# The first stage of an adaLN block (causal attention, mixture of experts) on 8 cores, rewritten: loads, mask, and who normalises the keys

## The chip, the cores and the metric

One Trainium2 chip, all 8 NeuronCores, one launch. Every core runs the same program on its own rows; no core talks to another. The metric is device time in microseconds (us) of the slowest core. Engines are named as the profile names them: PE (TensorE), ACT (ScalarE), DVE (VectorE), POOL (GpSimd), SP (the queue that only issues transfers).

## What is computed

x is 2 x 2048 x 128, float32. The reference, cut:

```python
mod = (silu(c) @ wmod).reshape(2, 6, 1, -1)            # sa, ca, ga, sb, cb, gb
ga, gb = sign(ga) * max(|ga|, 0.25), sign(gb) * max(|gb|, 0.25)
h = layernorm(x) * (1 + ca) + sa
x = x + ga * causal_attention(h, Wk, Wq, Wv)           # one head of 128
h = layernorm(x) * (1 + cb) + sb
x = x + gb * moe(h)          # sigmoid gate, top 2 of 8 experts (128-512-128, gelu) + 0.1 * shared expert
```

## The kernel before

**Tiling.** Four cores share a batch. The 2048 rows are dealt out in four groups of 512; in each group a core owns every fourth row, so it has four query tiles of 128 rows (own tile of group 0, 1, 3, 2 in this order, `ORDER`) and attends with them to 1, 2, 4 and 3 groups of 512 keys: 10 chunks of scores, 128x512 each. The keys of a group are permuted on the host so that the core's own rows come first in each group of 512.

**Order.** Every engine runs its own list, in order, written out in `TENSOR_STEPS`, `SCALAR_STEPS` and `VECTOR_STEPS` (step:number). An engine that waits holds all that stands behind it in its list. Three stages follow each other:

1. Prologue (to about 25 us). Keys arrive by group (L279). DVE takes statistics of each of 16 tiles (`stats`, L768; `moments`, L775). For each group ACT guesses the inverse root with Ln and Exp (`guess`, L607, L609) and DVE refines it (`newton1` to `newton3`, L784, L788, L792) and forms the shift (`shift`, L799), all on 128x4. ACT then normalises three of the four tiles of the group (`norm_act`, L615), DVE the fourth (`norm_dve`, L804). PE turns the group (`xT_mm`, L378), ACT copies it out (`xT_out`, L658). Beside this run silu of c, the modulation (`mods_mm`, L407: 2 vectors from the first part of wmod, 4 from the second), the product of Wq and Wk (`score_w_mm`, L415), the query shift (`shift_mm`, L422), the gates on POOL (`gates`, L323 to L335), the gated value weights (`ga_mm`, `value_g`, L758, L761), the row that the shift adds to the residual (`row_mm`, `row`, L432, L765).
2. Attention (to about 52 us). `q_mm`/`q_out` (L447, L826), scores (`s_mm`, L469) over a mask put into the same bank by a matmul (`mask_mm`, L460), maxima on DVE (`max`, L834), exponentials on ACT (`exp`, L624), turned (`pT_mm`, `pT_out`), times the keys (`pv_mm`, L485), out (`oT`, `attended_mm`, L495), `x1` (L860), its layernorm (`stats2`, `newton1:4` to `7` on 128x1), `xn2` (L804), turned (`h2T`, L501), split in a high and a low part (`h2_hi` L988, `h2_lo` L993), gate logits (L506, L997).
3. Experts (from `up_mm:0` at about 54 us). Nine slots, up and down, each product made of three matmuls of high and low parts (L383 to L385). The first slot's up product runs in two halves, `up_mm:0` for tiles 0 and 1 and `up_mm:1` for tiles 2 and 3. The weights are split by POOL, slot by slot: a cast (L343) and a subtraction (L345), both 128x1024 and both reading and writing SBUF. Eight slots are split ahead, the ninth when slot 0 is done.

**Queues.** SP issues the four key groups, the own rows (256 KB, `x_own`), then the nine expert slots (512 KB each, three buffers). ACT issues cols, the first part of wmod and all of wqkv. POOL issues the second part of wmod and the mask (256 KB, L315), waits for the mask (L317), then does the gates, two splits, adds the shift row to the own rows (L354) and goes on with six splits.

Of the kernel before, what the change touches and what calls it, by code (L numbers as in the profile page):

```python
# [6 lines left out]
ALU = mybir.AluOpType  # L7
ACT = mybir.ActivationFunctionType
# [28 lines left out]
class Steps:  # L37
# [16 lines left out]
    mods_mm:0 mods_mm:1 score_w_mm:0 xT_mm:0 mask_mm:0 shift_mm:0 xT_mm:1 ga_mm:0 q_mm:0 q_mm:1 row_mm:0  # L54
    mask_mm:2 s_mm:0 xT_mm:2 s_mm:1 xT_mm:3 pT_mm:0 s_mm:2 q_mm:2 q_mm:3 pv_mm:0 s_mm:3 s_mm:4 pT_mm:1 s_mm:5
# [7 lines left out]
    silu_exp:0 guess:0 guess:1 norm_act:0 mods_out:0 norm_act:1 guess:2 xT_out:0 guess:3 xT_out:1 norm_act:2  # L63
    norm_act:3 exp:0 xT_out:2 xT_out:3 pT_out:0 oT:0 exp:1 exp:2 pT_out:1 pT_out:2 exp:3 exp:4 exp:5 pT_out:3
# [5 lines left out]
    stats:0 stats:1 stats:2 silu:0 stats:3 stats:4 moments:0 stats:5 stats:6 stats:7 silu:1 newton1:0 newton2:0  # L70
    stats:8 stats:9 newton3:0 silu:2 stats:10 moments:1 stats:11 shift:0 stats:12 mods:0 newton1:1 stats:13
    newton2:1 newton3:1 shift:1 norm_dve:0 stats:14 moments:2 score_w:0 norm_dve:1 stats:15 moments:3 newton1:2
    q_bias:0 newton2:2 newton1:3 newton3:2 newton2:3 shift:2 value_g:0 q_out:0 newton3:3 q_out:1 shift:3
    norm_dve:2 norm_dve:3 max:0 row:0 max:1 q_out:2 row_sum:0 max:2 neg_max:1 row_sum:1 max:3 max:4 q_out:3
# [19 lines left out]
def adaln_attention_moe(nc, keys, own, mask, cols, wqkv, wmod, experts, out):  # L94
# [30 lines left out]
    COL_GATE_B, COL_C = COL_GATE + E, COL_GATE + 2 * E  # L125
    NCOLS = cols.shape[1]
# [7 lines left out]
    with ExitStack() as ctx:  # L134
# [11 lines left out]
        mask_sb = sb("mask_sb", [P, GROUP])  # L146
# [18 lines left out]
        x_own = sb("x_own", [P, OWN])  # L165
# [65 lines left out]
        xn_act, xn_dve, xT_mm, xT_ready = sem("xn_act"), sem("xn_dve"), sem("xT_mm"), sem("xT_ready")  # L231
# [40 lines left out]
        def _(sync):  # L272
# [26 lines left out]
        def _(pool):  # L299
# [6 lines left out]
            nc.gpsimd.memset(eps[:, :], LN_EPS)  # L306
# [3 lines left out]
            pool.dma_start(wmod_sb[:, wmod_cols(2, 4)], wmod[:, wmod_cols(2, 4)]).then_inc(wmod_in[1], 16)  # L310
# [64 lines left out]
        def _(pe):  # L375
# [58 lines left out]
            def x_T(g):  # L434
# [3 lines left out]
                pe.wait_ge(xn_dve, g + 1)  # L438
# [157 lines left out]
        def _(act):  # L596
# [3 lines left out]
            act.dma_start(wqkv_sb[:, :], wqkv).then_inc(wqkv_in, 16)  # L600
# [10 lines left out]
            def normalise(g):  # L611
                act.wait_ge(rstd_ready, g + 1)
                for t in range(ON_ACT):
                    at = group_cols(g, 1, t)
                    last = nc.scalar.activation(xn[:, at], xn[:, at], ACT.Identity, bias=ln_work[:, g, SHIFT, t:t + 1],  # L615
# [26 lines left out]
            for step, n in STEPS:  # L642
# [64 lines left out]
        def _(dve):  # L707
# [24 lines left out]

            def first_mods():
# [121 lines left out]
            def attended(p):  # L855
                wait_own("row_inv", p)
                if p == 0:
# [3 lines left out]
                                               scalar=row_inv[:, p:p + 1], in1=x_own[:, tile_cols(p)], op0=ALU.mult,  # L861
# [77 lines left out]
            for step, n in STEPS:  # L939
                if step == "silu":  # L940
                    silu_of_c(n)
                elif step == "mods":
# [9 lines left out]
                elif step == "stats":  # L952
# [3 lines left out]
                    tile_stats(g, t, xn[:, group_cols(g, 1, t)])  # L956
# [11 lines left out]
                elif step == "norm_dve":  # L968
                    normalise_keys(n)
# [125 lines left out]
```

## Time and profile before

| what | before |
|---|---|
| time, median of 3 runs | 118.89 us (118.19 to 119.57) |
| span of the profiled execution, slowest core (core 2) | 118.2 us |
| spans of the 8 cores | 114.7 to 118.2 us |
| busy: PE, DVE, ACT, POOL | 96.8, 84.5, 67.4, 49.9 us |
| chain that ended last | PE 56%, DVE 16%, issue 11%, DMA 7%, ACT 5% |

The span of the profiled execution is 0.7 us under the median of the runs and equal to the lowest of them. A busy share says how much of the span an engine worked; what an edit is worth is read from the stage in which it lies, from the wait that ends last there. The chain of work that ended last is followed back from the last instruction.

### The profile page before, as it was taken

To read this page: it belongs to the slowest core of one execution; us is meant where nothing else is said; L and a number is where in the kernel's file an instruction comes from. 1 tells how busy PE (TensorE), PEld (TensorE's weight loads), DVE (VectorE), ACT (ScalarE), POOL (GpSimd) and SP (SyncE) were. 2 spreads that over 40 slices of the span, in tenths; PEclk is the share of its full clock that TensorE was granted. 3 is DMA by queue.
4 is the path that set the end of the run, shared out by engine and by line. 5 is a ranking of instruction groups with operands and counts; after the bars stand their busy time and mean duration, and the time that the engine had idled before them with its cause. 6 is when DMAs were issued, how large, how long until landed. Compare 5 with 4: busy or idle time off the path is not lost.

```text
span 118.2 us, 2099 instructions; the slowest of 8 cores (114.7 to 118.2 us)
## 1 busy us (share of the span) xinstructions
PE 96.8 (82%) x459; PEld 76.8 (65%) x459; DVE 84.5 (72%) x218; ACT 67.4 (57%) x138; POOL 49.9 (42%) x48
## 2 busy tenths in 40 slices
PE   0006893889999999959899998999997999999680
PEld 0006772257669789939688885778885888888470
DVE  0257779942475289775409999999837999989992
ACT  0334653183338949343179967392959898989000
POOL 5200589759999999000000075000003627096600
PEclk9999999999999999995557999999999999999999
DMA  1999930550434450000000000001894000000002
GB/s 27 208 261 314 329 139 3 175 177 3 144 93 143 161 177 0 8 0 0 0 0 0 0 0 3 8 0 40 188 310 178 0 0 6 0 0 6 0 0 89
DMA packets 4076, 9.42 MB, mean 80 GB/s; under 512 B 600, under 2 KB 1112, under 8 KB 4064
## 3 DMA queue, kind: packets, MB, share of 16 engines
q1 hardware_dynamic: 3472, 8.41, 23.2%
q0 software_dynamic: 160, 0.52, 1.5%
q10 hardware_dynamic: 432, 0.36, 1.3%
q8 instruction: 4, 0.07, 0.2%
q14 instruction: 8, 0.07, 0.1%
HBM read 9.01 MB, written 0.28 MB: 79 GB/s over the span
## 4 chain that ended last, share of the span: by engine, by line
PE 56%; DVE 16%; issue 11%; DMA 7%; ACT 5%; SPq 1%; DVEq 1%; ACTq 0%
PE bank L383 14%; PE bank L385 12%; PE bank L384 12%; PE bank L469 8%; DMA xn<-keys 7%; PE bank L378 5%; DVE ln_work L792 4%; DVE a_lo L921 4%; PE bank L485 2%; ACT probs L679 2%; PE bank L506 2%; DVE xn L936 1%; DVE pick L881 1%; SPq L279 1%; ACT xn L615 1%
## 5 line engine op out<-in xcount | busy, mean ns | idle before, releaser
L921 DVE TENSOR_TENSOR a_lo<-probs,a_hi 128x512 fp32r<-128x512 f32 x36 | 28.4, 818 | 0.3
L679 ACT ACTIVATE probs<-bank,cols_sb 128x512 f32<-128x512 f32 x36 | 24.1, 689 | 7.3 <-PE bank L385 4.8
L362 POOL TENSOR_TENSOR xn<-xn 128x512 f32<-128x512 f32 x6 | 10.9, 1824 | 26.1 <-DVE xn L936 25.8
L345 POOL TENSOR_TENSOR w_lo<-raw,w_hi 128x1024 fp32r<-128x1024 f32 x9 | 21.3, 2364 | 1.3
L343 POOL CAST w_hi<-raw 128x1024 fp32r<-128x1024 f32 x9 | 9.6, 1070 | 21.6 <-PE bank L385 21.5
L383 PE MATMUL bank<-a_hi,w_hi 128*128 128x512 f32 (+1 forms) x40 | 15.3, 382 | 2.5 <-DVE a_lo L921 1.6
L383 PE MATMUL bank<-h_hi,w_hi 128*128 128x512 f32 (+1 forms) x40 | 16.7, 417 | 0.3 <-ACT probs L679 0.3
L384 PE MATMUL bank<-h_lo,w_hi 128*128 128x512 f32 (+1 forms) x40 | 16.2, 404 | 0.0
L385 PE MATMUL bank<-h_hi,w_lo 128*128 128x512 f32 (+1 forms) x40 | 16.2, 404 | 0.0
L913 DVE CAST a_hi<-probs 128x512 fp32r<-128x512 f32 x18 | 11.2, 625 | 6.6 <-ACT probs L679 6.6
L384 PE MATMUL bank<-a_lo,w_hi 128*128 128x512 f32 (+1 forms) x40 | 14.8, 370 | 0.0
L385 PE MATMUL bank<-a_hi,w_lo 128*128 128x512 f32 (+1 forms) x40 | 14.7, 368 | 0.0
L469 PE MATMUL bank<-xT,queries 128*128 128x512 f32 x20 | 12.4, 722 | 0.0
L687 ACT CAST a_hi<-probs 128x512 fp32r<-128x512 f32 x18 | 11.1, 618 | 0.8
L383 PEld LDWEIGHTS bank<-a_hi,w_hi 128*128 128x128 f32 x40 | 7.5, 188 | 5.5 <-issue 4.2
L407 PE MATMUL bank<-silu,wmod_sb 128*128 128x1 f32 x12 | 2.7, 351 | 10.0 <-DVE silu L728 10.0
L383 PEld LDWEIGHTS bank<-h_hi,w_hi 128*128 128x128 f32 x40 | 8.8, 221 | 2.0 <-issue 0.6
L834 DVE TENSOR_REDUCE chunk_max<-bank 128x1 f32<-128x512 f32 x9 | 6.0, 686 | 5.7 <-PE bank L469 5.7
L485 PE MATMUL bank<-probsT,xn 128*128 128x128 f32 x80 | 9.9, 275 | 0.0
L385 PEld LDWEIGHTS bank<-h_hi,w_lo 128*128 128x128 f32 x40 | 8.8, 219 | 1.5
L384 PEld LDWEIGHTS bank<-h_lo,w_hi 128*128 128x128 f32 x40 | 8.8, 220 | 1.4
L485 PEld LDWEIGHTS bank<-probsT,xn 128*128 128x128 f32 x80 | 9.4, 192 | 0.0
(119 smaller groups left out, 159.2 us busy)
## 6 DMA issues: line engine op xcount, KB each, us to landing
raw<-experts SPq DMA_DIRECT2D x9, 512.0 KB, 3.9
probsT<-route_scratch SPq DMA_DIRECT2D x8, 256.0 KB, 7.4
xn<-keys SPq DMA_DIRECT2D x4, 256.0 KB, 6.4
wmod_sb<-wmod POOLq DMA_DIRECT2D x1, 256.0 KB, 8.0
x_own<-own SPq DMA_DIRECT2D x1, 256.0 KB, 9.6
mask_sb<-mask POOLq DMA_DIRECT2D x1, 256.0 KB, 8.7
out<-xT SPq DMA_DIRECT2D x2, 128.0 KB, 1.8
wqkv_sb<-wqkv ACTq DMA_DIRECT2D x1, 192.0 KB, 7.3
```

The costliest lines, as they stand in the source:

```text
L343: nc.gpsimd.tensor_copy(w_hi[:, s % SPLIT, :], raw[:, s % RAW, :]).then_inc(w_hi_done, 1)
L345: nc.gpsimd.tensor_tensor(w_lo[:, s % SPLIT, :], raw[:, s % RAW, :], w_hi[:, s % SPLIT, :].bitcast(F32), ALU.subtract).then_inc(w_ready, 1)
L362: nc.gpsimd.tensor_tensor(acc[:, :], acc[:, :], yw[:, u % 2, :], ALU.add).then_inc(acc_ready, 1)
L383: nc.tensor.matmul(dst, w_hi_part, m_hi, start=start, stop=False)
L384: nc.tensor.matmul(dst, w_hi_part, m_lo, start=False, stop=False)
L385: return nc.tensor.matmul(dst, w_lo_part, m_hi, start=False, stop=stop)
L469: nc.tensor.matmul(dst, queries[:, tile_cols(p)], xT[:, group_cols(k)], start=not masked, stop=True).then_inc(score_done, 1)
L485: mm = nc.tensor.matmul(pv_ps, xn[:, at], probsT[:, p % 2, at], start=first and t == 0, stop=last and t == TPG - 1)
L679: nc.scalar.activation(a_sb[:, u % 2, at], bank[UP_BANK[f]][:, :], ACT.Gelu, bias=cols_sb[:, COL_BU + u * FC + f:COL_BU + u * FC + f + 1]) ...
L687: nc.scalar.copy(a_hi[:, u % 2, at], a_sb[:, u % 2, at]).then_inc(a_hi_act, 1)
L913: nc.vector.tensor_copy(a_hi[:, u % 2, at], a_sb[:, u % 2, at]).then_inc(a_hi_dve, 1)
L921: nc.vector.tensor_tensor(a_lo[:, u % 2, at], a_sb[:, u % 2, at], a_hi[:, u % 2, at].bitcast(F32), ALU.subtract).then_inc(a_lo_done, 1)
```

## The change

- The keys land in a buffer of their own, `xk`, and are normalised from there into `xn`. The own rows are read from it (tile 0 of each group), so the transfer of `own` goes. The sum with the shift row goes to a new `residual`.
- The mask is no longer loaded. POOL makes `ahead` (column minus row) with an iota, and DVE makes each of the four 128x128 tiles of `mask_r` from it and a column of cols (`seen:0` to `seen:3`).
- The second part of wmod leaves POOL's queue, and the value third of wqkv leaves ACT's; both stand on SP's queue behind the keys, ahead of the experts.
- ACT runs one Exp on a constant ahead of everything that waits for data.
- POOL normalises the fourth tile of each key group in the place of DVE. Its list: `normalise(0)`, `normalise(1)`, the gates, `normalise(2)`, `normalise(3)`, one split, the residual, seven splits.
- Newton's steps on 128x1 (the norms of the attention's result) become `tensor_scalar` with pointer scalars; on 128x4 they stay `scalar_tensor_tensor`.
- The three lists are put in another order up to `q_out:3` (DVE), `oT:0` (ACT) and `q_mm:2` (PE). Behind that they are unchanged.

```diff
 TENSOR_STEPS = """
-    mods_mm:0 mods_mm:1 score_w_mm:0 xT_mm:0 mask_mm:0 shift_mm:0 xT_mm:1 ga_mm:0 q_mm:0 q_mm:1 row_mm:0
-    mask_mm:2 s_mm:0 xT_mm:2 s_mm:1 xT_mm:3 pT_mm:0 s_mm:2 q_mm:2 q_mm:3 pv_mm:0 s_mm:3 s_mm:4 pT_mm:1 s_mm:5
+    mods_mm:0 score_w_mm:0 shift_mm:0 mask_mm:0 xT_mm:0 q_mm:0 s_mm:0 xT_mm:1 mods_mm:1 q_mm:1 mask_mm:2 s_mm:1
+    s_mm:2 pT_mm:0 xT_mm:2 ga_mm:0 xT_mm:3 row_mm:0 q_mm:2 q_mm:3 pv_mm:0 s_mm:3 s_mm:4 pT_mm:1 s_mm:5
...
 SCALAR_STEPS = """
+    silu_exp:0 guess:0 norm_act:0 guess:1 xT_out:0 norm_act:1 guess:2 xT_out:1 exp:0 mods_out:0 norm_act:2 guess:3
+    xT_out:2 pT_out:0 norm_act:3 xT_out:3 oT:0 exp:1 exp:2 pT_out:1 pT_out:2 exp:3 exp:4 exp:5 pT_out:3
...
 VECTOR_STEPS = """
+    stats:0 stats:1 stats:2 stats:3 silu:0 moments:0 silu:1 silu:2 stats:4 stats:5 newton1:0 newton2:0 newton3:0
+    shift:0 seen:0 seen:1 seen:2 seen:3 mods:0 score_w:0 stats:6 stats:7 moments:1 q_bias:0 stats:8
+    stats:9 newton1:1 newton2:1 newton3:1 shift:1 q_out:0 stats:10 stats:11 moments:2 max:0 stats:12
+    q_out:1 stats:13 newton1:2 newton2:2 newton3:2 shift:2 max:1 stats:14 stats:15 moments:3 max:2
+    neg_max:1 value_g:0 newton1:3 newton2:3 newton3:3 shift:3 row:0 q_out:2 row_sum:0
...
-                sync.dma_start(xn[:, group_cols(g)], keys[g]).then_inc(keys_in[g], 16)
-            sync.dma_start(x_own[:, :], own).then_inc(own_in, 16)
+                sync.dma_start(xk[:, group_cols(g)], keys[g]).then_inc(keys_in[g], 16)
+            sync.dma_start(wmod_sb[:, wmod_cols(2, 4)], wmod[:, wmod_cols(2, 4)]).then_inc(wmod_in[1], 16)
+            sync.dma_start(wqkv_sb[:, 2 * P:3 * P], wqkv[:, 2 * P:3 * P]).then_inc(wqkv_in[1], 16)
...
-            pool.dma_start(mask_sb[:, :], mask).then_inc(mask_in, 16)
-            pool.wait_ge(mask_in, 16)
-            nc.gpsimd.tensor_copy(mask_r[:, :], mask_sb[:, :]).then_inc(mask_ready, 1)
...
+            def normalise(g):
+                pool.wait_ge(rstd_ready, g + 1)
+                for t in range(ON_ACT, TPG):
+                    at = group_cols(g, 1, t)
+                    last = nc.gpsimd.tensor_scalar(xn[:, at], xk[:, at], ln_work[:, g, RSTD, t:t + 1],
+                                                   ln_work[:, g, SHIFT, t:t + 1], ALU.mult, ALU.add)
+                last.then_inc(xn_pool, 1)
+
+            normalise(0)
+            normalise(1)
             gates()
+            normalise(2)
+            normalise(3)
...
-            for s in range(2):
-                split_expert(s)
-
-            pool.wait_ge(own_in, 16)
+            split_expert(0)
             pool.wait_ge(row_ready, 1)
...
+            act.wait_ge(eps_ready, 1)
+            nc.scalar.activation(exp_first[:, :], eps[:, :], ACT.Exp)
...
+            def seen(t):
+
+                if t == 0:
+                    dve.wait_ge(cols_in, 16)
+                    dve.wait_ge(ahead_ready, 1)
+                nc.vector.tensor_scalar(mask_r[:, tile_cols(t)], ahead[:, :], cols_sb[:, COL_SEEN + t:COL_SEEN + t + 1],
+                                        MASKED, ALU.is_gt, ALU.mult).then_inc(mask_ready, 1)
...
+                if tiles == 1:
+                    if step == 1:
+                        dve.wait_ge(guess_ready, norm + 1)
+                        done = nc.vector.tensor_scalar(work, guess, guess, -0.5, ALU.mult, ALU.mult)
+                    elif step == 2:
+                        wait_own("newton", norm, 1)
+                        done = nc.vector.tensor_scalar(work, moments[:, norm, 0:1, 1], LN_EPS, work, ALU.add, ALU.mult)
+                    else:
+                        wait_own("newton", norm, 2)
+                        done = nc.vector.tensor_scalar(rstd, work, 1.5, guess, ALU.add, ALU.mult)
+                    count_of["newton", norm, step] = signal(done)
+                    return
```

## Rows read from the trace of the kernel before

**Rows 1.** Timeline of DVE, core 2: start, duration (us), line, operation, count [idle before].
```profile
7.24 0.29 DVE L768 BATCH_NORM_STATS2 stats<-xn 128x6 f32<-128x128 f32 x1 [0.42 <-DMA xn<-keys]
8.61 0.16 DVE L784 SCALAR_TENSOR_TENSOR ln_work<-ln_work 128x4 f32<-128x4 f32 x1 [0.17 <-ACT ln_work L609]
8.88 0.16 DVE L788 SCALAR_TENSOR_TENSOR ln_work<-moments,ln_work 128x4 f32<-128x4 f32 x1
10.40 0.14 DVE L799 SCALAR_TENSOR_TENSOR ln_work<-moments,ln_work 128x4 f32<-128x4 f32 x1
20.61 0.40 DVE L826 TENSOR_SCALAR queries<-bank,q_scale 128x128 f32<-128x128 f32 x1
20.93 2.19 DVE L792 SCALAR_TENSOR_TENSOR ln_work<-ln_work 128x4 f32<-128x4 f32 x1
23.36 0.15 DVE L799 SCALAR_TENSOR_TENSOR ln_work<-moments,ln_work 128x4 f32<-128x4 f32 x1
23.43 0.59 DVE L804 TENSOR_SCALAR xn<-xn,moments,ln_work 128x128 f32<-128x128 f32 x2
```
**Rows 2.** Timeline of POOL, core 2: of eight splits the first and the last, the residual between.
```profile
16.09 1.04 POOL L343 CAST w_hi<-raw 128x1024 fp32r<-128x1024 f32 x1
20.75 2.35 POOL L345 TENSOR_TENSOR w_lo<-raw,w_hi 128x1024 fp32r<-128x1024 f32 x1
24.96 1.27 POOL L354 TENSOR_TENSOR x_own<-x_own,shift_row 128x512 f32<-128x512 f32 x1 [1.86 <-DVE shift_row L765]
44.77 2.37 POOL L345 TENSOR_TENSOR w_lo<-raw,w_hi 128x1024 fp32r<-128x1024 f32 x1
```
**Rows 3.** Timeline of PE, core 2.
```profile
9.97 2.69 PE L407 MATMUL bank<-silu,wmod_sb 128*128 128x1 f32 x12 [9.97 <-DVE silu L728]
21.15 2.05 PE L469 MATMUL bank<-xT,queries 128*128 128x512 f32 x2
26.61 1.06 PE L378 MATMUL bank<-ident,xn 128*128 128x128 f32 x4
31.05 1.88 PE L469 MATMUL bank<-xT,queries 128*128 128x512 f32 x4
```
**Rows 4.** Timeline of ACT, core 2.
```profile
4.86 1.28 ACT L645 ACT_TABLE_LOAD   x1 [4.86 <-DMA cols_sb<-cols]
13.39 1.26 ACT L615 ACTIVATE xn<-xn,ln_work 128x128 f32<-128x128 f32 x3 [0.48 <-DVE ln_work L799]
15.05 0.59 ACT L658 COPY xT<-bank 128x512 f32<-128x512 f32 x1
```
**Rows 5.** Core 0: the normalisation of an attended tile on DVE, POOL's last split.
```profile
45.27 2.21 DVE L804 TENSOR_SCALAR xn<-x,moments,ln_work 128x128 f32<-128x128 f32 x1
45.03 2.36 POOL L345 TENSOR_TENSOR w_lo<-raw,w_hi 128x1024 fp32r<-128x1024 f32 x1
```
**Rows 6.** Windows of 3 us, core 2: busy of PE, PEld, DVE, ACT, POOL; granted clock; DMA share; GB/s.
```profile
51.00:54.00 3.00, 1.78 (x9) 1.44 (x9) 2.40 (x12) 1.34 (x5) 0.00 (x0) 0.88 0.00 0
54.00:57.00 3.00, 3.00 (x15) 3.00 (x16) 1.03 (x6) 0.30 (x2) 0.00 (x0) 0.50 0.00 0
```
**Rows 7.** First expert matmul on core 2 and core 7, then ACT's table load before the gelus.
```profile
54.25 0.56 PE L383 MATMUL bank<-h_hi,w_hi 128*128 128x256 f32 x1
53.50 0.36 PE L383 MATMUL bank<-h_hi,w_hi 128*128 128x256 f32 x1
59.92 1.28 ACT L679 ACT_TABLE_LOAD   x1 [0.48 <-PE bank L385]
57.41 1.28 ACT L679 ACT_TABLE_LOAD   x1 [0.33 <-PE bank L385]
```
**Rows 8.** Core 1: scores 3 and 4, POOL's last split, the first expert matmul.
```profile
27.75 1.88 PE L469 MATMUL bank<-xT,queries 128*128 128x512 f32 x4
44.21 2.35 POOL L345 TENSOR_TENSOR w_lo<-raw,w_hi 128x1024 fp32r<-128x1024 f32 x1
52.41 0.56 PE L383 MATMUL bank<-h_hi,w_hi 128*128 128x256 f32 x1
```

More of the change, by code:

```diff
@@ L69 @@
 VECTOR_STEPS = """
[L70 to L74, printed above, removed]
+    stats:0 stats:1 stats:2 stats:3 silu:0 moments:0 silu:1 silu:2 stats:4 stats:5 newton1:0 newton2:0 newton3:0
[3 more added lines that the diff above has]
+    neg_max:1 value_g:0 newton1:3 newton2:3 newton3:3 shift:3 row:0 q_out:2 row_sum:0
+    row_sum:1 max:3 max:4 q_out:3
     row_inv:0 max:5 max:6 neg_max:2 row_inv:1 x1:0 stats2:0 max:7 moments2:0 max:8 max:9 x1:1 neg_max:3 stats2:1
@@ L91, with adaln_attention_moe @@
 WEIGHED = ((), (), (0,), (), (), (1, 2), (3, 4), (5,), (6,))
-def adaln_attention_moe(nc, keys, own, mask, cols, wqkv, wmod, experts, out):
+def adaln_attention_moe(nc, keys, cols, wqkv, wmod, experts, out):
     D = P
@@ L145, in adaln_attention_moe @@
         eps = sb("eps", [P, 1])
-        mask_sb = sb("mask_sb", [P, GROUP])
+        ahead = sb("ahead", [P, P])
+        exp_first = sb("exp_first", [P, 1])
         mask_r = sb("mask_r", [P, GROUP], F32R)
@@ L614, in normalise @@
                     at = group_cols(g, 1, t)
[L615 removed]
+                    last = nc.scalar.activation(xn[:, at], xk[:, at], ACT.Identity, bias=ln_work[:, g, SHIFT, t:t + 1],
                                                 scale=ln_work[:, g, RSTD, t:t + 1])
@@ L941, in _ @@
                     silu_of_c(n)
+                elif step == "seen":
+                    seen(n)
                 elif step == "mods":
@@ L1034, in given @@
         return nc.dram_tensor(name, shape, F32, kind="ExternalInput").ap()
-    adaln_attention_moe(nc, given("keys", GROUPS, P, GROUP), given("own", P, OWN), given("mask", P, GROUP),
-                        given("cols", P, n_cols), given("wqkv", P, 3 * P), given("wmod", P, 6 * P),
+    adaln_attention_moe(nc, given("keys", GROUPS, P, GROUP), given("cols", P, n_cols), given("wqkv", P, 3 * P), given("wmod", P, 6 * P),
                         given("experts", P, slots, 2 * f),
@@ L1043, in visible @@
 def visible(core):
-    i, j = np.arange(P)[:, None], np.arange(P)[None, :]
-    tiles = [np.where((j < i) | ((j == i) & (r <= core)), 0.0, MASKED) for r in remainders(core)]
-    return np.concatenate(tiles, axis=1).astype(np.float32)
+    return np.broadcast_to(np.asarray([0.0 if r <= core else -1.0 for r in remainders(core)], np.float32), (P, SHARE))
 def remainders(core):
@@ L1081 @@
         keys = tiles[:, remainders(share)].transpose(0, 2, 1, 3).reshape(GROUPS, P, GROUP)
-        own = tiles[list(ORDER), share].transpose(1, 0, 2).reshape(P, OWN)
-        cols = np.concatenate([bu.reshape(slots * fc, P).T, bd.T, gate_w.T, gate_b, c[b][:, None]], axis=1)
-        in_maps.append({"keys": np.ascontiguousarray(keys), "own": np.ascontiguousarray(own), "mask": visible(share),
-                        "cols": np.ascontiguousarray(cols), "wqkv": wqkv, "wmod": wmod, "experts": experts})
+        cols = np.concatenate([bu.reshape(slots * fc, P).T, bd.T, gate_w.T, gate_b, c[b][:, None],
+                               visible(share)], axis=1)
+        in_maps.append({"keys": np.ascontiguousarray(keys), "cols": np.ascontiguousarray(cols), "wqkv": wqkv, "wmod": wmod, "experts": experts})
     nc = build_program(slots, f, in_maps[0]["cols"].shape[1])
```

48 lines of the change are left out of this document (20 added, 28 removed).

## The prediction

> **What bounds the kernel now.** I read, in this order, the page with its 40 slices, the cores, the windows of 3 us, and then the timelines of each engine up to the first expert matmul, on core 2 (the slowest) and on cores 0, 1 and 7 beside it. The reader should see three stages. From the first expert matmul at 54.25 [rows 7] to the end PE is nearly always busy, and the change touches nothing there: that stage follows its start one for one. So the question is when that matmul starts, and how TensorE's clock stands then. In the attention, PE works without a gap from 24 us to 50 us. In the prologue no engine is full; each waits for another in its list.
>
> One thing runs through the first two stages. When POOL subtracts or casts expert weights, some DVE instructions stop: a 128x4 Newton step that takes 0.16 takes 2.19 and ends when the subtraction that began at 20.75 ends [rows 1, 2]. On core 0 a normalisation that takes about 0.35 takes 2.21 and ends with the subtraction of 45.03 [rows 5]. Maxima, reciprocals and everything that reads one operand from PSUM go through at full speed. Held are, in these timelines, the instructions with two tensors in SBUF and the 128x128 tensor_scalar from SBUF to SBUF. The splits run from 16.09 to 47.14 [rows 2]; from the subtraction at 20.75 to that at 44.77 there are six splits, the residual (1.2 to the next) and 1.86 of waiting, so (24.02 - 1.2 - 1.86) / 6 = 3.49 for one. After 47.14 nothing of DVE is held until the experts.
>
> **The transfers.** Own rows and mask are 512 KB less ahead of the experts, and POOL's queue carries nothing. The second key group came at 7.24 with DVE idle for it [rows 1]. At worst nothing changes, 7.24; at best, with the queues beside it a third lighter, the 6.2 since the issue at about 1 shrink to 4.2, 5.2. I take 6.7, an estimate, since POOL's transfers started last. The late parts of wmod and wqkv (320 KB) are needed only at 17 us and 23 us, behind keys that before were all in at 11 us. Hidden. The expert slots are needed by POOL at 25 us: hidden.
>
> **To the first shift.** ACT's table load of 1.28 [rows 4] goes under the wait for cols: silu is ready 1.3 earlier. That alone moves only the modulation. Then DVE: stats 4 and 5 (0.29 each with the tail [rows 1], 0.5 in all) from 6.7, three Newton steps and the shift at 0.27 each, as from 8.61 to 8.88 [rows 1]: first shift at 8.2, before 10.40.
>
> **To the first queries.** The mask costs DVE four tensor_scalar of 128x128, two of which take 0.59 [rows 1]: 1.2, to 9.4. No row of before shows this comparison; its ends are 1.0 and 1.6 (four times 0.40, the slower form). Modulation out (three small ones of 0.16) 0.5 and score weights (two of 128x128) 0.5, to 10.4. Then PE at its slow rate, which the rows show by two scores matmuls in 2.05 at 21.15 where four took 1.88 at 31.05 [rows 3]: query shift 0.4 and mask 0.6 (estimates, under the 0.85 of one scores matmul), four transposes 0.9 (1.06 with their tail at 26.61), ACT's copy 0.6 [rows 4], query matmul 0.65, its copy 0.4 [rows 1], and 0.1 for each hand-over, less what overlaps: the queries of tile 0 are ready at 14.2. Before it was 21.0. Here the change gains 6.8.
>
> **And gives most of it back.** The new lists put between this point and the fourth group's shift a chain that goes through PE three times. Scores 0: 1.7 (two matmuls in 2.05 with the tail [rows 3]); transposes of group 1: 0.9; four modulation vectors, 0.45 each at first (six in 2.69 [rows 3]), in all 1.5; queries 1: 0.4 and 0.5 to copy: 19.25. Stats 13, Newton and shift of group 2: 1.4; ACT's three tiles: 1.3 [rows 4]; transposes 0.7; the gate row 0.3, since value_g stands ahead of Newton 3 on DVE: 23.0. Value weights 0.6, Newton and shift of group 3: 1.1. The fourth shift is at 24.7, where before it was at 23.36 [rows 1]. If PE is at the slow rate all the way it is 27; if at the full rate all the way, 22. From there ACT 1.3, transposes 0.5 to 0.9, copy 0.6, queries 2 and 3, values 0: scores 3 start at 28.8 at the full rate and 30.4 at the slow one, against 31.05 [rows 3]. So the attention gains 0.65 to 2.3, and ends by about 48 to 50 in place of 50.5.
>
> **POOL.** Its share of the keys is four tensor_scalar of 128x128. No row shows it; one instruction costs more than nothing and less than the 1.27 of two operands of 128x512 [rows 2]. I take 0.4; beside ACT's 1.26 for three tiles it is hidden to the upper end. The price is elsewhere: normalise(3) stands ahead of the first split. The first split begins at 25.1 in place of 16.09; eight at 3.48 and the residual of 1.27 [rows 2] end at 54.2 in place of 47.14. No expert weight comes late by that (slot 0 at 28.6 for 55), but DVE is held until 54.2, so all through the layernorms of the attended tiles. This is the cover that goes: before, the last two tiles' instructions ran after the splits.
>
> **What is held.** The Newton steps of 128x1 before are of the held kind. Their new form has one tensor in SBUF and 128x1. No row shows a tensor_scalar of this size under a split. Ends: never held, 0.16; or held like 128x128, up to 2.2. I take not held, since the reciprocals and reductions of 128x1 with one input are not. Left are `xn2` and `h2_lo`, eight instructions. A split holds DVE for 1.04 and 2.35 of every 3.48, so one that arrives at any time waits 0.95 on average (2.35² and 1.04², halved, over 3.48).
>
> Followed through with the phases of 54.2: with scores 3 at 28.8, `xn2:0` ends at 44.2, `xn2:1` at 47.7, `h2_lo:0` waits for 50.8, `xn2:2` for 52.1, and `h2_lo:1` arrives at 53.6 and leaves at 55.2: first expert matmul at 55.4. With scores 3 at 30.4, `xn2:2` is held from 52.9 to 54.5, and the matmul comes at 56.6. Against 54.25 that is 1.15 to 2.35 later. Core 1 shows the same thing in the kernel before: its scores 3 start 3.3 earlier than core 2's, but its first expert matmul only 1.84 earlier, since its splits end at 46.56 [rows 8].
>
> The Trainium skill (SBUF — State Buffer, "Who interferes with whom") says that DVE and GpSimd share one port pair, and that whichever issues second is blocked for the whole of the other's instruction, when the DVE instruction has two SBUF inputs or is a copy, cast or tensor_scalar in a two-port mode. The trace agrees: 2.19 and 2.21 us, ending with the subtraction. Without that rule nothing would be held, and the later splits would leave 0.65 to 2.3 of gain; with it, for `xn2` and `h2_lo`, the sum is the one above.
>
> **Clock.** From 54 to 57 us the granted clock is 0.50, the level of 1.2 GHz, after a window in which PE was busy for 1.78 of 3 us [rows 6]. Core 7 kept 2.4 GHz: from its first expert matmul to ACT's table load it took 3.91, core 2 took 5.67 [rows 7], so the low level costs 1.8. PE is no busier ahead of this point in the new kernel, so I take no difference; the ends are 1.8 gained and, as core 2 pays already, nothing lost.
>
> **Sum**, for the slowest core: between 1.15 and 2.35, taken at 1.4, nearer to the full rate: before, PE had no gap from 24.02 and was slow at 26.61 and at the full rate at 31.05 [rows 3], and in the new order it has hardly a gap from 14.25 to 19.3. The profiled execution of 118.2 becomes 119.6. The median of the runs lies 0.7 above it: 118.89 + 1.4 = 120.3.
>
> **Rivals.**
> - The forecast, splits too late: 119.9 to 121.3 on the median. Chance 0.42.
> - The other side, faster: PE at the full rate from the first scores on. Then scores, transposes, modulation and queries lose 2.7 between 14.2 and the fourth shift, which comes at 22.0; splits end at 51.5, the first expert matmul is at 52.6, 1.65 earlier: 117.2. It decides from a fourth shift at 23.5 or before (splits end by 53, nothing held behind them). For it: PE has hardly a gap there. Against: before, it was at the slow rate at 21.15 and at 26.61 [rows 3]. Should the clock stay up as on core 7, 1.8 more: 115.4. Chance 0.28.
> - The new Newton steps are held too. Twelve more instructions are held, of which, one after each cast and each subtraction, two pass in each 3.48, or three where two slip through together. By the split's end at 54.2 DVE has got to `xn2:1`, from which the kernel before took 5.45 to its first expert matmul: at worst 59.7, in the middle 58: 4 later, 122.9, up to 124.3. Chance 0.14. The same page of the Trainium skill counts tensor_scalar among the instructions that can take the shared pair; by it this rival holds if one element is enough. No row here shows it.
> - Nothing in sum: the holds fall into the gaps between cast and subtraction, and 1.2 of gain in the attention is kept: 118.9. Chance 0.16.
>
> **Chances.** About 1% (1.2 us) is what a measurement of this kernel can tell. Faster by more: 0.27. Within: 0.16 and the near edge of the forecast, 0.24. Slower: 0.49. The range takes in the faster case short of its extra clock, and half of the held Newton steps: 116.0 to 123.0.
>
> **What would show it.** Right: the fourth `shift` (L799's successor) near 24.7, the last subtraction on POOL at about 54, `xn2` and `h2_lo` of 1 to 2.3 us, scores 3 near 29 to 30, the first expert matmul at 55 to 57. Wrong: the last subtraction before 52; Newton steps of 128x1 over 0.2; transposes of group 1 at 0.6 for four; the clock at 2.4 GHz where it was at half.

## The result, and the profile after

The changed kernel takes 124.89 us (median of 5, 124.49 to 125.40) against 118.89 us (5 runs, 118.19 to 120.68): ratio 1.0502, 95% interval 1.0438 to 1.0565. It is 6.0 us slower, where 1.4 slower was forecast, and lies outside the range of 116.0 to 123.0. (Some executions of this chip have groups of cores at a lower clock; all ratios here leave them out, the medians do not.)

The page of the changed kernel, slowest core (core 6); under the busy shares the 40 slices:

```profile
span 123.0 us, 2103 instructions; the slowest of 8 cores (118.6 to 123.0 us)
PE 97.2 (79%) x459; PEld 76.4 (62%) x459; DVE 80.6 (66%) x218; ACT 68.3 (56%) x139; POOL 49.2 (40%) x50
PE   0037599953899999982786999699999999999940
...
POOL 4010203407999999997000008300000807152940
PEclk9999999997569999999769999999999999999997
```

A slice is 3.08 us. PE's row has a dip at the ninth and tenth digit (25 to 31 us), with a lower granted clock at its end and behind it, and one at the nineteenth (55 to 58 us). POOL's block of splits ends in that nineteenth digit; before, it ended three digits earlier. The eight cores fall into two kinds: five with spans of 118.6 to 120.4 us, three with 121.7 to 123.0.

DVE of core 6, timeline (start, duration, line, operation); it answers to [rows 1]:

```profile
6.97 0.49 DVE L789 BATCH_NORM_STATS2 stats<-xk 128x6 f32<-128x128 f32 x2 [0.89 <-DMA xk<-keys]
8.15 0.16 DVE L832 SCALAR_TENSOR_TENSOR ln_work<-moments,ln_work 128x4 f32<-128x4 f32 x1
8.33 0.92 DVE L751 TENSOR_SCALAR mask_r<-ahead,cols_sb 128x128 fp32r<-128x128 f32 x4
10.42 0.29 DVE L765 COPY score_w<-bank 128x128 f32<-128x128 f32 x1 [0.78 <-PE bank L428]
14.61 0.41 DVE L852 TENSOR_SCALAR queries<-bank,q_scale 128x128 f32<-128x128 f32 x1 [1.00 <-PE bank L460]
20.30 0.41 DVE L852 TENSOR_SCALAR queries<-bank,q_scale 128x128 f32<-128x128 f32 x1 [2.10 <-PE bank L460]
26.51 0.29 DVE L779 TENSOR_TENSOR value_g<-bank,wqkv_sb 128x128 f32<-128x128 f32 x1 [0.84 <-PE bank L440]
27.90 0.16 DVE L832 SCALAR_TENSOR_TENSOR ln_work<-moments,ln_work 128x4 f32<-128x4 f32 x1
```

Second keys, first shift and first queries are early, as forecast; the fourth shift (27.90; 25.5 to 27.9 over the cores) is far behind the 23.36 of before. PE of the same core shows why; it answers to [rows 3]:

```profile
15.16 2.04 PE L482 MATMUL bank<-xT,queries 128*128 128x512 f32 x2 [0.67 <-DVE queries L852]
17.00 1.06 PE L391 MATMUL bank<-ident,xn 128*128 128x128 f32 x4
20.86 3.75 PE L482 MATMUL bank<-xT,queries 128*128 128x512 f32 x4 [0.24 <-DVE queries L852]
24.41 1.06 PE L391 MATMUL bank<-ident,probs 128*128 128x128 f32 x4
25.26 0.96 PE L391 MATMUL bank<-ident,xn 128*128 128x128 f32 x4
26.06 0.27 PE L440 MATMUL bank<-ident,ga_wide 128*128 128x128 f32 x1
29.57 1.08 PE L391 MATMUL bank<-ident,xn 128*128 128x128 f32 x4 [3.23 <-ACT xn L630]
34.16 2.92 PE L482 MATMUL bank<-xT,queries 128*128 128x512 f32 x4
...
52.76 1.96 PE L498 MATMUL bank<-probsT,xn 128*128 128x128 f32 x16
...
60.60 0.56 PE L396 MATMUL bank<-h_hi,w_hi 128*128 128x256 f32 x1
```

Four scores matmuls of 128x512 took 3.75 at 20.86, where four took 1.88 in [rows 3]. The transposes of group 2 (25.26) and the gate row (26.06) stand behind them in PE's list. DVE waits for these scores first (1.23 us, for the maximum of tile 1), then for the gate row, and only then makes Newton 3 and the fourth shift. PE in turn has nothing to do for 3.23 us, until ACT has normalised group 3. The last two lines are the last value matmuls of the attention and the first expert matmul. Windows of 3 us behind that gap (busy of PE, PEld, DVE, ACT, POOL; granted clock; DMA share; GB/s):

```profile
27.00:30.00 3.00, 0.43 (x2) 0.46 (x3) 0.75 (x5) 1.65 (x4) 1.61 (x3) 0.90 0.01 3
30.00:33.00 3.00, 2.60 (x13) 2.34 (x12) 0.76 (x3) 0.58 (x1) 3.00 (x2) 0.50 0.00 0
33.00:36.00 3.00, 3.00 (x10) 1.97 (x10) 0.00 (x0) 1.53 (x5) 2.86 (x3) 0.50 0.55 175
60.00:63.00 3.00, 2.81 (x13) 2.84 (x14) 1.48 (x8) 0.50 (x2) 0.00 (x0) 0.52 0.00 0
```

After the idle stretch the granted clock is 0.50, the level of 1.2 GHz, from 30 to 36 us. Before, it was 1.00 there. POOL of core 6, answering to [rows 2]: the normalisation of group 3, the first split right behind it, the last.

```profile
28.24 0.45 POOL L344 TENSOR_SCALAR xn<-xk,ln_work 128x128 f32<-128x128 f32 x1 [4.96 <-DVE ln_work L832]
28.64 1.04 POOL L358 CAST w_hi<-raw 128x1024 fp32r<-128x1024 f32 x1
...
55.43 2.34 POOL L360 TENSOR_TENSOR w_lo<-raw,w_hi 128x1024 fp32r<-128x1024 f32 x1
```

And DVE again, under the last splits (answering to [rows 5]), where a new Newton step stands beside the wide instructions:

```profile
47.86 0.20 DVE L806 TENSOR_SCALAR ln_work<-ln_work 128x1 f32<-128x1 f32 x1
...
48.80 2.10 DVE L837 TENSOR_SCALAR xn<-x,moments,ln_work 128x128 f32<-128x128 f32 x1
...
52.27 2.12 DVE L837 TENSOR_SCALAR xn<-x,moments,ln_work 128x128 f32<-128x128 f32 x1
...
56.58 1.34 DVE L1019 TENSOR_TENSOR h_lo<-h2T,h_hi 128x128 fp32r<-128x128 f32 x1 [0.18 <-ACT h2T L654]
```

The first expert matmul (L396) is at 60.60 on this core, at 55.9 on core 7; before at 54.25 [rows 7]. The two kinds of cores differ in what the last split holds. On the five short ones it is `h2_lo:1`, and the first expert matmul comes 0.3 us behind the end of the last subtraction. On the three long ones it is `h2_lo:0` (56.58 above); two Newton steps, `xn2:2` and `h2_lo:1` still have to follow, and the matmul comes 2.8 to 2.9 behind. The three long ones are also those on which the four scores matmuls took longest (3.66 to 3.75 against 2.95 to 3.36); that this sets which instruction the last split meets is likely and not shown.

**Where the 4.8 us between the two profiled executions came from** (span 118.2, core 2, against 123.0, core 6): scores 3 start at 34.16 instead of 31.05, 3.1 later; the last value matmul of the attention ends at 54.7 instead of 50.6, so another 1.0; from there to the first expert matmul it takes 5.9 instead of 3.65, 2.25 more; and the experts take 1.55 less (62.40 from the first matmul to the end, before 63.95), and the low clock level is left sooner, which fits: core 6 has it from 60 to 63 us, core 2 of the kernel before had it from 54 to 63 ([rows 6] is its beginning). 3.1 + 1.0 + 2.25 - 1.55 = 4.8. The remaining 1.2 of the 6.0 comes, by an estimate, from which executions were profiled: in later runs of the same kernel the slowest core lay at 117.2 where the time was 118.77, about 1.6 under it; so a span of 118.2 belongs to a time of about 119.8, 0.9 above the median. The changed kernel's 123.0 belongs to 124.53, 0.4 under its median. (The two slowest cores are not the same core, so this sum says where the time lies and not, by itself, what caused it.)

### The profile page after: what moved, and what is told of

It is laid out like the page before. It is cut to its first block, busy times and chain, and to the rows that moved or that the text cites. A ratio compares the mean times of both kernels' runs of the same rounds, so it can differ in the third digit from the quotient of the medians.

```text
span 123.0 us, 2103 instructions; the slowest of 8 cores (118.6 to 123.0 us)
## 1 busy us (share of the span) xinstructions
PE 97.2 (79%) x459; PEld 76.4 (62%) x459; DVE 80.6 (66%) x218; ACT 68.3 (56%) x139; POOL 49.2 (40%) x50
## 4 chain that ended last, share of the span: by engine, by line
PE 52%; DVE 16%; issue 13%; DMA 6%; ACT 5%; POOL 3%; POOLq 1%; ACTq 1%; DVEq 1%
PE bank L482 10%; PE bank L396 8%; PE bank L398 7%; PE bank L397 7%; PE bank L391 6%; DMA wqkv_sb<-wqkv 6%; PE bank L498 5%; DVE a_lo L947 4%; POOL xn L375 3%; DVE a_hi L939 3%; PE bank L460 2%; DVE pick L907 2%; DVE xn L962 2%; ACT probs L692 2%; PE bank L420 1%
## 5 line engine op out<-in xcount | busy, mean ns | idle before, releaser
L947 DVE TENSOR_TENSOR a_lo<-probs,a_hi 128x512 fp32r<-128x512 f32 x36 | 25.8, 746 | 0.3
L396 PE MATMUL bank<-h_hi,w_hi 128*128 128x512 f32 (+1 forms) x40 | 15.9, 396 | 1.4 <-ACT probs L692 1.2
L396 PE MATMUL bank<-a_hi,w_hi 128*128 128x512 f32 (+1 forms) x40 | 15.1, 377 | 1.1 <-DVE a_lo L947 0.9
L398 PE MATMUL bank<-h_hi,w_lo 128*128 128x512 f32 (+1 forms) x40 | 15.4, 385 | 0.0
L397 PE MATMUL bank<-h_lo,w_hi 128*128 128x512 f32 (+1 forms) x40 | 15.4, 385 | 0.0
L482 PE MATMUL bank<-xT,queries 128*128 128x512 f32 x20 | 13.7, 802 | 0.9 <-DVE queries L852 0.9
L498 PE MATMUL bank<-probsT,xn 128*128 128x128 f32 x80 | 10.8, 290 | 0.0
L498 PEld LDWEIGHTS bank<-probsT,xn 128*128 128x128 f32 x80 | 10.3, 206 | 0.0
L396 PEld LDWEIGHTS bank<-h_hi,w_hi 128*128 128x128 f32 x40 | 8.1, 202 | 3.2 <-issue 2.0
L396 PEld LDWEIGHTS bank<-a_hi,w_hi 128*128 128x128 f32 x40 | 7.5, 188 | 3.6 <-issue 2.3
L398 PEld LDWEIGHTS bank<-h_hi,w_lo 128*128 128x128 f32 x40 | 8.1, 202 | 1.5
L397 PEld LDWEIGHTS bank<-h_lo,w_hi 128*128 128x128 f32 x40 | 8.1, 202 | 1.3
```

The source lines that it names most:

```text
L396: nc.tensor.matmul(dst, w_hi_part, m_hi, start=start, stop=False)
L397: nc.tensor.matmul(dst, w_hi_part, m_lo, start=False, stop=False)
L398: return nc.tensor.matmul(dst, w_lo_part, m_hi, start=False, stop=stop)
L482: nc.tensor.matmul(dst, queries[:, tile_cols(p)], xT[:, group_cols(k)], start=not masked, stop=True).then_inc(score_done, 1)
L498: mm = nc.tensor.matmul(pv_ps, xn[:, at], probsT[:, p % 2, at], start=first and t == 0, stop=last and t == TPG - 1)
L947: nc.vector.tensor_tensor(a_lo[:, u % 2, at], a_sb[:, u % 2, at], a_hi[:, u % 2, at].bitcast(F32), ALU.subtract).then_inc(a_lo_done, 1)
```

## The experiments

Landmarks of each kernel, read per core from its timelines, in us; lowest to highest of the 8 cores. "Held" is what the one-column Newton steps, `xn2` and `h2_lo` took in all over their undisturbed durations.

| kernel | fourth shift | attention ends (PE) | held | first expert matmul | spans | ratio to before (95%) |
|---|---|---|---|---|---|---|
| before | 20.1–23.6 | 47.2–50.6 | 2.5–4.5 | 52.4–54.2 | 114.7–118.2 | 1 |
| after | 25.5–27.9 | 51.4–54.7 | 2.3–5.1 | 55.9–60.6 | 118.6–123.0 | 1.0502 (1.0438–1.0565) |
| e1_newton_old | 24.7–27.1 | 50.6–53.9 | 6.0–7.6 | 57.6–62.3 | 120.4–125.1 | 1.0614 (1.0516–1.0712) |
| e2_splits_in_gaps | 26.1–27.2 | 51.9–53.2 | 0.1–2.1 | 54.5–56.4 | 116.2–118.2 | 1.0113 (1.0045–1.0181) |
| e3_norms_first | 17.2–18.4 | 45.2–51.1 | 3.0–5.0 | 51.5–56.9 | 115.0–120.0 | 1.0261 (1.0154–1.0368) |
| e5_fillers | 23.3–24.7 | 49.5–50.8 | 3.2 | 54.3–55.7 | 117.5–118.9 | no interval |
| g2_after_pause | 24.0–26.8 | 50.1–53.1 | 0.1 | 52.6–55.7 | 123.7–126.8 | 1.0879 (1.0784–1.0975) |
| f3_new_parts_old_lists | 16.1–17.2 | 43.4–45.3 | 2.3–4.4 | 49.1–50.5 | 111.9–114.5 | 0.9771 (0.9662–0.9881) |
| e4_before_late_splits | 17.6–18.8 | 43.5–45.0 | 7.7–8.8 | 52.7–54.0 | 115.7–117.3 | 1.0031 (0.9991–1.0072) |
| f5_before_newton | 20.0–23.1 | 47.1–50.7 | 0.1–3.3 | 51.6–54.2 | 113.7–116.8 | 0.9992 (0.9939–1.0044) |
| f1_late_newton | 17.8–19.4 | 43.4–45.5 | 1.5–4.8 | 48.0–50.7 | 111.4–113.9 | 0.9842 (0.9747–0.9936) |
| g3_before_pause | 17.5–19.2 | 43.2–44.8 | 0.1–1.1 | 46.0–47.4 | 111.0–113.0 | 0.9722 (0.9638–0.9806) |
| g1_new_parts_pause | 15.7–16.9 | 43.6–44.8 | 0.7–1.6 | 46.3–47.4 | 111.7–113.7 | 0.9678 (0.9602–0.9754) |

**e1_newton_old: the Newton steps of 128x1 back in their old form.**

```diff
-                if tiles == 1:
+                if False:
```

> The new kernel (124.9 us) with Newton's steps on 128x1 back in their old form of two tensors. Theory (in the new kernel the splits overlap the layernorms of the attended tiles, and only the new form lets the Newton steps through): some of the twelve steps are held for 1 to 2.3 us, the first expert matmul comes 1 to 3 us later, 126 to 128. Rival (the form does not matter, since DVE then waits for the next split anyway): 124.9, within 0.5.

126.58 us (125.24 to 127.34, 5 runs). Its old steps are held under the splits, as at 51.35 on core 0 (2.14), where the new ones take 0.20 to 0.21:

```profile
51.10 0.14 DVE L817 SCALAR_TENSOR_TENSOR ln_work<-ln_work 128x1 f32<-128x1 f32 x1
51.35 2.14 DVE L821 SCALAR_TENSOR_TENSOR ln_work<-moments,ln_work 128x1 f32<-128x1 f32 x1
```

The median is 1.7 above the changed kernel's, inside what was expected, though the two intervals overlap by a little. The stretch from the attention's end to the first expert matmul is longer on every core (7.0 to 8.7 us against 3.8 to 6.4). So the new form is not held, and it helped the changed kernel.

Up to the layernorms this kernel is the changed one, and on two of its cores the four scores matmuls of tiles 1 and 2 happened to run at the full rate: 1.96 us, with the fourth shift at 24.7 and 24.8 and the attention's end at 50.6 and 50.8. On the four cores where they took 3.75 the shift came at 26.3 to 27.1 and the end at 53.1 to 53.9.

**e2_splits_in_gaps: the splits of experts 0, 1 and 2 go where POOL waits**, behind `normalise(1)`, `normalise(2)` and `normalise(3)`. The other five follow the residual.

```diff
             normalise(1)
+            split_expert(0)
             gates()
             normalise(2)
+            split_expert(1)
             normalise(3)
+            split_expert(2)
```

> The new kernel with POOL's first split between its normalise(1) and the gates and its second between normalise(2) and normalise(3), where POOL idled for 5 us each. Theory (late splits hold xn2 and h2_lo): the last subtraction ends near 51 in place of 57.8, scores 3 start where they did (34), the first expert matmul comes about 2 us earlier, 122.5 to 123. Rival (only the order of the lists and PE's slow rate cost the time): 124.9. A third outcome, the first split delays the gates and value_g: later than 125.

Ratio 1.0113, from three executions; the profiled one took 119.69. The splits end at 49.0 to 50.1 in place of 55.3 to 57.8, and the first expert matmul follows the attention by 2.6 to 3.2 in place of 3.8 to 6.4. The gain is 4.6 us (0.0389 of 118.89), twice what was expected. Not all of it is the splits: averaged over the cores the attention ends where it did, within 0.2 us, and the first expert matmul comes 2.1 earlier; the latest one comes 4.2 earlier (56.4 and 60.6), of which 1.5 is that no core's attention ended as late as core 6's 54.7. So the late block of splits costs 2.1 us on the mean core and 2.7 on the slowest. The two kinds of cores are gone: the mechanism forecast is there. But without it the changed kernel is still no faster than the one before, since its attention ends later.

**e5_fillers: PE kept busy** with 66 matmuls of 128x128 into an unused bank, put where it waits.

```diff
+                elif (step, n) == ("s_mm", 0):
+                    fill(4)
+                elif (step, n) == ("xT_mm", 3):
+                    fill(24)
```

> The new kernel with 66 matmuls of 128x128 more on TensorE (into a bank nothing uses yet), put where it waits in the prologue: 22 ahead of the modulation, four at each of five waits, 24 ahead of the fourth group's transposes. Their result is overwritten. Theory (TensorE at its slow rate is part of the cost): transposes of four take 0.6 in place of 1.06 from the first group on, scores 0 to 2 half as long, the fourth shift near 24, 120 to 122. Rival (the rate does not matter, the waits do): 124.9 or later by what the fillers take.

120.46 us in a single execution, so there is no interval. PE of core 2:

```profile
18.86 1.95 PE L482 MATMUL bank<-xT,queries 128*128 128x512 f32 x4 [0.43 <-DVE queries L871]
22.05 0.63 PE L391 MATMUL bank<-ident,xn 128*128 128x128 f32 x4 [0.80 <-POOL xn L344]
...
30.88 1.88 PE L482 MATMUL bank<-xT,queries 128*128 128x512 f32 x4
```

The four scores matmuls take 1.95 in place of 3.75, the transposes of group 2 wait for their data and no longer for PE, the fourth shift comes at 23.3 to 24.7, and scores 3 start at 30.9. The attention ends 0.8 to 3.9 us earlier, core by core, 2.65 in the mean (49.5 to 50.8 against 51.4 to 54.7). That is about what TensorE's rate between 14 and 36 us is worth, and the cores of e1 and of g2 that ran these scores at the full rate without fillers say the same (attention's end at 50.1 to 50.8). Even so the fourth shift is hardly earlier than the latest of before (23.6), and the attention ends no earlier: the rate explains a part of the loss, the order has to explain the rest.

**e3_norms_first: DVE makes the statistics, Newton steps and shifts of groups 2 and 3 ahead of the first maximum**; the guesses on ACT and POOL's normalisations likewise, PE's list untouched.

```diff
...
             normalise(1)
-            gates()
             normalise(2)
             normalise(3)
+            gates()
```

> The new kernel with the statistics, Newton steps and shifts of groups 2 and 3 ahead of the first maximum on DVE, their guesses and normalising likewise on ACT, and all four normalisations of POOL ahead of the gates; TensorE's list as it is. Theory (the new lists let the fourth group wait for scores and gates): the fourth shift near 20 in place of 27.9, scores 3 near 31 in place of 34.2, splits end near 52: 119.5 to 121. Rival (PE's slow rate alone sets it): scores 3 stay at 34, only the splits end earlier, 123. Rival (late splits alone): also 123.

Ratio 1.0261, 122.07 us: between the 119.5 to 121 expected and the rivals' 123. The fourth shift is 7.2 to 9.6 us earlier, core by core, but scores 3 only 0.9 to 6.6. On core 3 group 2 is normalised by ACT at 19.3, and PE turns it at 24.63, since the scores of tile 1 stand ahead:

```profile
20.23 3.75 PE L482 MATMUL bank<-xT,queries 128*128 128x512 f32 x4 [0.24 <-DVE queries L852]
23.78 1.06 PE L391 MATMUL bank<-ident,probs 128*128 128x128 f32 x4
24.63 0.92 PE L391 MATMUL bank<-ident,xn 128*128 128x128 f32 x4
```

**f3_new_parts_old_lists: every new part, but the three lists in the manner of before** (the norms of all four groups and the modulation, and with it the gates, ahead of the first scores). They are close to the lists of before, not the same, since the new steps have to stand somewhere. POOL's list stays that of the changed kernel.

```diff
-    mods_mm:0 score_w_mm:0 shift_mm:0 mask_mm:0 xT_mm:0 q_mm:0 s_mm:0 xT_mm:1 mods_mm:1 q_mm:1 mask_mm:2 s_mm:1
-    s_mm:2 pT_mm:0 xT_mm:2 ga_mm:0 xT_mm:3 row_mm:0 q_mm:2 q_mm:3
+    mods_mm:0 score_w_mm:0 mods_mm:1 xT_mm:0 mask_mm:0 shift_mm:0 xT_mm:1 ga_mm:0 q_mm:0 q_mm:1 row_mm:0
+    mask_mm:2 s_mm:0 xT_mm:2 s_mm:1 xT_mm:3 pT_mm:0 s_mm:2 q_mm:2 q_mm:3
...
```

> The new kernel with all its parts (loads, mask on chip, first Exp, POOL's normalising, new Newton form) and its three lists put back, up to the end of the prologue, in the order of before: the norms of all four groups and the gates ahead of the first scores. Theory (the new order is what costs, not the parts): queries 2 ready by 23 to 25 in place of 30 to 33, splits end by 48, 114 to 117. Rival (the new parts cost by themselves: POOL's normalising, mask on DVE, late wmod): 120 or more.

115.82 us, ratio 0.9771: 9.1 us under the changed kernel and 3.1 under the kernel before. The same parts, in nearly the old order, are a gain. The loss lies in the order of the three lists; the late splits are a consequence of it, since they start behind the fourth shift, which here comes at 16.1 to 17.2.

**e4_before_late_splits: the kernel before, its splits behind the fourth shift.**

```diff
+            pool.wait_ge(rstd_ready, GROUPS)
             for s in range(2):
                 split_expert(s)
```

> The kernel before (118.9) with one wait more: no expert weight is split until the fourth shift is done. Theory: the holds of 2.2 us go from the prologue, the fourth shift comes near 18 in place of 23.4, the splits end near 49 and hold a little more of the layernorms: 116.5 to 118. Rival (the order of splits is what makes the new kernel slow, whatever the prologue does): 120 or more.

118.98, ratio 1.0031: nothing, where 116.5 to 118 was expected. In between, much moved: the attention ends 2.3 to 6.7 us earlier, core by core, and all of it is lost again until the first expert matmul (core 0, DVE):

```profile
39.59 2.21 DVE L805 TENSOR_SCALAR xn<-x,moments,ln_work 128x128 f32<-128x128 f32 x1
41.84 0.86 DVE L785 SCALAR_TENSOR_TENSOR ln_work<-ln_work 128x1 f32<-128x1 f32 x1
43.20 2.01 DVE L789 SCALAR_TENSOR_TENSOR ln_work<-moments,ln_work 128x1 f32<-128x1 f32 x1 [0.49 <-DVE ln_work L785]
45.31 0.87 DVE L793 SCALAR_TENSOR_TENSOR ln_work<-ln_work 128x1 f32<-128x1 f32 x1
46.29 2.44 DVE L805 TENSOR_SCALAR xn<-x,moments,ln_work 128x128 f32<-128x128 f32 x1
```

**f5_before_newton and f1_late_newton: the new form of the Newton steps, in the kernel before and in e4.**

> The kernel before with the new form of Newton's 128x1 steps alone. Theory: on cores 0, 2, 4, 5, 7 the attention's matmuls cover those holds (0 to 0.5 us gained), on cores 1, 3, 6 up to 2 us, and these are not the slowest: 118 to 119. Rival (the holds of 2.7 to 4.5 us are on the path everywhere): 116.

> The kernel before with two changes: no expert weight split until the fourth shift (alone 118.98 us: the attention ended 6 us earlier and the first expert matmul did not, DVE being held for 7.7 to 8.8 us under the splits), and Newton's 128x1 steps in their new form. Theory (the time from the attention's end to the first expert matmul is what the splits hold): about 4 us less of holds, first expert matmul at 50 to 51, 115 to 116. Rival (what sets the start is the end of the splits, whatever is held): 118.5 to 119.

118.65 (ratio 0.9992) as expected, and 116.86 (0.9842; e4 without it 1.0031, and the intervals do not meet), short of the 115 to 116 expected. Alone each edit is worth nothing; together they are worth 2 us: the first brings the attention forward into the splits, the second lets its layernorms pass through them.

**g2_after_pause, g1_new_parts_pause, g3_before_pause: no split while the layernorms run.** In the changed kernel ahead of split 4, in f3 and f1 ahead of split 6:

```diff
             def split_expert(s):
+                if s == 4:
+                    pool.wait_ge(h2_lo_done, TILES)
```

> The changed kernel, and the split of expert 4 and those behind it wait until all four low parts of the layernorm's output are made (GpSimd stands still from about 44 to 58 us and makes four splits behind that, under the expert matmuls). Everything ahead of 44 us is untouched, so the fourth shift (25.5 to 27.9) and the end of the attention's value matmuls (50.6 to 54.7 over the cores) must stay. If the two kinds of cores of the changed kernel (spans 117 to 120 and 122 to 124) are only the phase of the splits against the wide VectorE operations, no wide operation is held (0 to 0.3 us), the first expert matmul comes 3.0 to 3.8 us behind the end of attention on every core (before the pause up to 6.4), and the spans lie at 116 to 119.5: time 119.5 to 121, ratio 1.00 to 1.02. If the slow cores come from attention itself, the time stays at 123 to 125. The late splits must not be waited for: the fifth expert starts near 80 us.

> All parts of the change with lists in the order of before, and the splits of experts 6 and 7 wait until the four low parts are made (GpSimd stands still from 37 to about 49). Without the pause: attention's end 43.4 to 45.3, first expert matmul 49.1 to 50.5, held 2.3 to 4.4 us, time 115.8. The theory that the splits are the only thing that delays the layernorm stage expects no held operation, first expert matmul 3.0 to 3.8 us behind attention's end, at 46.8 to 48.8, spans 109.5 to 112.5, time 113 to 114.5 (ratio 0.95 to 0.965). If the stage is bound by TensorE and ScalarE at a low granted clock instead, less than 1 us is gained and the time is 115 to 116.

> The kernel before with three edits: splits only behind the fourth shift, the new form of the one-column Newton steps, and the same pause ahead of split 6. It has none of the change's new sources of data (rows from the raw keys, mask on chip, GpSimd as normaliser). Without the pause 116.9, attention's end 43.4 to 45.5, first expert matmul 48.0 to 50.7. With it: no held operation, first expert matmul at 46.8 to 49, time 113.5 to 115.5. If it comes within 0.5 us of the version that has the change's parts and the same pause, the new sources are worth nothing that can be measured, and the whole gain lies in where GpSimd's work stands.

g2 went against me: 129.75 us, ratio 1.0879, though nothing is held any more and the first expert matmul comes 2.6 behind the attention on all cores. The four splits moved under the first experts, where DVE casts and subtracts 128x512 of activations (DVE, then PE, then a window, of core 0):

```profile
61.72 2.33 DVE L941 CAST a_hi<-probs 128x512 fp32r<-128x512 f32 x1
...
65.42 2.34 DVE L906 TENSOR_TENSOR tie<-score,best 128x32 f32<-128x32 f32 x1
```
```profile
65.64 0.77 PE L398 MATMUL bank<-a_hi,w_hi 128*128 128x512 f32 x1 [2.82 <-DVE a_lo L949]
...
69.38 0.77 PE L398 MATMUL bank<-a_hi,w_hi 128*128 128x512 f32 x1 [2.12 <-DVE a_lo L949]
...
72.25 0.77 PE L398 MATMUL bank<-a_hi,w_hi 128*128 128x512 f32 x1 [1.25 <-DVE a_lo L949]
```
```profile
66.00:69.00 3.00, 1.26 (x3) 0.45 (x2) 3.00 (x2) 0.00 (x0) 2.85 (x3) 0.50 0.22 91
```

PE waits three times for DVE, 6.2 us in all, and falls to the level of 1.2 GHz from 66 to 78 us. Four splits there cost far more than they did under the layernorms. g1 and g3 push only two splits behind: 115.09 us (0.9678) and 115.64 (0.9722), both above what was expected (113 to 114.5 and 113.5 to 115.5), though their first expert matmuls came when they should. On core 0, g1's first expert matmul is 2.5 earlier than f3's (47.2 and 49.7), its end only 0.8 earlier (112.4 and 113.2); in g1 PE then waits 2.7 us for the low parts of the activations from DVE, in f3 0.7, which points the same way as g2. g1 is the fastest kernel measured here, 3.7 us under the kernel before; but its interval overlaps that of f3, as g3's does that of f1, and g3, which has none of the new parts except the Newton form, lies 0.5 from g1. That the rows from the raw keys, the mask on chip and GpSimd's normalisation give anything by themselves is not shown.

## Why the prediction was wrong, step by step

- **Transfers, first shift: right; mask: smaller than its range.** The second key group came at 6.97 (taken 6.7), the shift at 8.15 (8.2); the four mask tiles took 0.92 (1.2, ends 1.0 and 1.6).
- **First queries: 15.0 on core 6, 13.4 to 15.0 over the cores (taken 14.2).** The step "score weights 0.5, to 10.4" missed a wait: the product of Wq and Wk waits for wqkv on ACT's queue, 7.43 us to landing, and `score_w` for that product until 10.42. It is small.
- **The chain to the fourth shift: the step that failed.** "Transposes 0.7 ... 23.0" and from it 24.7; measured 25.5 to 27.9. My chain went from queries 1 by DVE and ACT straight to the transposes of group 2, and left out what stands ahead of them in PE's own list: the mask, scores 1 and 2 and the transposes of probabilities. It also left out that DVE's list has the maxima of these scores ahead of Newton 3. At the full rate they nearly fit beside DVE and ACT (e5: 23.3 to 24.7). At the slow rate they don't: ACT had group 2 ready at 23.14 and PE turned it at 25.26. Of the 3.2 us on core 6, 0.8 were there at the first queries and 1.45 at queries 1 (20.7 for 19.25); 1.9 more came between them and the gate row (26.3 for 23.0), which is this gap. On core 6 even my slow end of 27 was passed; on core 2 PE came to the full rate within scores 1 and 2 (3.15 for the four), and the shift is at 26.2.
- **Scores 3 at 28.8 to 30.4, a gain of 0.65 to 2.3: wrong in sign.** They start at 34.16 on core 6, 31.2 to 34.2 over the cores. Most of it is the late shift handed on. From the fourth shift to scores 3 I took 4.1 us at the full rate and 5.7 at the slow one, and leaned to the full rate, since PE would have hardly a gap; it took 6.3 on core 6 and 5.35 to 6.3 over the cores. The gap that I had not seen is there: ACT's three tiles leave PE idle for 3.23 us, and 6 us at the granted clock of 0.50 follow. The attention ends at 51.4 to 54.7, not at 48 to 50.
- **POOL: right in length, wrong in start.** From the fourth shift to the end of the splits I took 29.5 us, and it is 29.9 (27.90 to 57.77). They end at 55.3 to 57.8 (54.2).
- **What is held: right, and if anything smaller than forecast.** `xn2` and `h2_lo` are held, the new Newton steps are not (0.20 to 0.21). Net of the attention's gain of 0.65 to 2.3 given up, the 1.15 to 2.35 later meant 3.0 to 3.4 more between attention and experts. Measured are 2.25 more on core 6. What I did not have is the spread: I followed one phase of splits against layernorms, but every core has its own, and that stretch takes 3.8 us on cores 0 and 1 and 6.4 on core 5. The time takes the worst.
- **Clock at the experts: off by 1.55 us the good way.** Core 6 pays the low level at the first experts again, but for a shorter time than core 2 did. What I had not looked for is the dip at 30 to 36 us.
- **Trace against median: wrong by 0.9**, as worked out above. (The band of 119.9 to 121.3 is 120.0 to 121.2 by its own terms; nothing rests on that.)
- **The rivals.** "Faster" needed a fourth shift at 23.5 or before; with PE kept busy by fillers (e5) it came at 23.3 to 24.7, in the changed kernel not before 25.5, and in e1 and g2, whose prologue is the same, not before 24.0. Even where the scores ran at the full rate, then, the condition was met on two cores of e5 alone. "Newton held too" gave 122.9 to 124.3, near the measured time, by a mechanism that e1 and the rows refute. The Trainium skill's page "SBUF — State Buffer", section "Who interferes with whom", says that copies, casts and tensor_scalar can take the port pair that DVE shares with GpSimd, when their operands allow a mode that uses both ports. Casts of 128x512 (2.33 in g2) and tensor_scalar of 128x128 (2.10) agree; a tensor_scalar of one element per partition was never held (0.20 to 0.22).

## What to carry to other kernels

Walk the list of every engine that a chain passes, and count what is queued ahead on it at the slow rate too; the chain of data alone gives a time that is too early. Work of GpSimd on SBUF is a resource to be placed: name the stretch it leaves and the one it enters, since in one it fills waits (e2), in the next it holds layernorms (after, e4), and under the experts it starves PE (g2). Where the time is the slowest of eight cores, a hold whose length depends on phase counts at its worst phase, not at its mean.

## What was not expected of the hardware

- The granted clock reads 1.00 in the windows from 15 to 27 us of core 6, where four scores matmuls took 3.75, twice the 1.88 of the full rate. That is as slow as three of the four at 34.16 that ran at a granted 0.50 (the clock rose again at 36 us, so the four took 2.92). The column does not show the slow rate at the start of the kernel; the duration of a known matmul does.
- Two edits each worth nothing (1.0031, 0.9992) gave 0.9842 together, and the changed kernel became 4.5 us slower by the ratios (g2) when every hold was taken out of its layernorms and the four splits went under the experts.
- A 128x32 tensor_tensor of the gate took 2.34 under a split (g2, 65.42): what is held waits to the end of the split, however small it is.
